# A graph kernel on one core: two gathered chunks split by one instruction instead of two

**Profile.** The page is one execution under the profiler, slowest core; times in us unless marked ns, Lnnn a source line. Parts: engine busy times, 40 slices in busy tenths (PEclk is TensorE's granted clock), DMA queues, the critical chain, the costliest instruction groups (busy, mean ns, idle before and its releaser), DMA issues.

```text
span 2343.0 us, 35392 instructions
## 1 busy us (share of the span) xinstructions
PE 1925.8 (82%) x6448; PEld 1104.3 (47%) x6449; DVE 1515.0 (65%) x3191; ACT 1226.4 (52%) x2402; POOL 1762.0 (75%) x1725
## 2 busy tenths in 40 slices
PE   3888888889889888888848788887887887887877
PEld 2555555545555555555524444444444444444443
DVE  4677776767767777776745555665665665665654
ACT  2555555555546555554535555555555554555554
POOL 4777777777777777777737777777777777777773
PEclk9899999989898999999979998999999999999989
DMA  5776767777777777777747767777777777777774
GB/s 202 237 227 209 227 211 222 217 214 223 214 219 221 215 220 228 220 221 219 216 123 209 227 213 222 229 227 232 219 225 228 222 227 226 233 226 224 228 230 130
DMA packets 199163, 508.57 MB, mean 217 GB/s; under 512 B 57521, under 2 KB 57521, under 8 KB 198762
## 3 DMA queue, kind: packets, MB, share of 16 engines
q0 software_dynamic: 129360, 424.14, 59.4%
q1 hardware_dynamic: 69786, 84.25, 11.7%
HBM read 469.86 MB, written 38.40 MB: 217 GB/s over the span
## 4 chain that ended last, share of the span: by engine, by line
DMA 28%; issue 23%; POOL 20%; PE 14%; DVE 7%; ACT 6%; POOLq 2%; ACTq 0%; DVEq 0%; SPq 0%
POOL rows L370 19%; DMA rows<-x,idx 14%; DMA rows<-h,idx 13%; PE psH L482 6%; DVE low L716 4%; ACT high L533 4%; PE psA L473 4%; PE psA L474 2%; ACT squares L555 1%; POOL idx L378 1%; DVE u L767 1%; DVE ha L757 1%; PE psA L477 1%; POOLq L78 1%; ACT xT L540 1%
## 5 line engine op out<-in xcount | busy, mean ns | idle before, releaser
L716 DVE TENSOR_TENSOR low<-rows,high 128x512 fp32r<-128x512 f32 x1400 | 940.2, 689 | 726.1 <-ACT high L533 723.1
L533 ACT ACTIVATE high<-rows 128x512 fp32r<-128x512 f32 x1400 | 832.6, 622 | 874.1 <-DMA rows<-h,idx 439.2
L370 POOL DMA_INDIRECT rows<-x,idx x808 | 867.3, 1073 | 246.4 <-issue 191.5
L370 POOL DMA_INDIRECT rows<-h,idx x808 | 837.7, 1037 | 283.9 <-issue 216.6
L473 PE MATMUL psA<-high,hot 128*125 128x512 f32 x1400 | 814.4, 582 | 201.1 <-DVE low L716 136.6
L474 PE MATMUL psA<-low,hot 128*125 128x512 f32 x1400 | 580.9, 415 | 0.0
L473 PEld LDWEIGHTS psA<-high,hot 128*125 128x125 f32 x1400 | 278.8, 199 | 581.2 <-issue 307.4
L462 PE MATMUL psC<-ones,hot 128*125 128x2 f32 x800 | 342.3, 428 | 154.5 <-DVE low L716 129.9
L482 PE MATMUL psH<-w,xT 128*125 128x512 f32 x800 | 441.8, 636 | 1.5 <-issue 1.5
L482 PE MATMUL psH<-w,aT 128*125 128x512 f32 x800 | 428.0, 619 | 0.0
L462 PEld LDWEIGHTS psC<-ones,hot 128*125 128x125 f32 x800 | 159.5, 199 | 374.4 <-DVE low L716 212.8
(11 more groups left out here) (83 smaller groups left out, 920.9 us busy)
## 6 DMA issues: line engine op xcount, KB each, us to landing
rows<-x,idx POOLq DMA_INDIRECT x808, 5.7
rows<-h,idx POOLq DMA_INDIRECT x808, 4.7
xs<-x SPq DMA_DIRECT2D x50, 250.0 KB
x<-x1o SPq DMA_DIRECT2D x50, 250.0 KB
h<-h1o SPq DMA_DIRECT2D x50, 250.0 KB
xs<-h SPq DMA_DIRECT2D x50, 250.0 KB
xr<-x SPq DMA_DIRECT2D x50, 250.0 KB
out<-x1o SPq DMA_DIRECT2D x50, 250.0 KB
```

What stands on the lines that cost most here:

```text
L370: pool.indirect_dma_start(rows[:, c, :], None, table[L], bass.IndirectOffsetOnAxis(ap=idx[:, k, c:c + 1], axis=0), engine_sem=s_desc).then ...
L533: act.activation(high[:, i % PARTS, :], rows[:, c, :], ACT.Copy).then_inc(s_high, 1)
L716: v.tensor_tensor(low[:, i % PARTS, :], rows[:, c, :], high[:, i % PARTS, :].bitcast(F32), ALU.subtract).then_inc(s_low, 1)
```

**Starting point.**

| What | before |
| --- | --- |
| median of 3 executions | 2341.91 us |
| profiled execution, first to last instruction | 2343.0 us |
| busy PE / DVE / ACT / POOL | 1925.8 / 1515.0 / 1226.4 / 1762.0 us |
| share of the span PE / DVE / ACT / POOL | 82% / 65% / 52% / 75% |
| mean granted TensorE clock, share of full | 0.928 |
| DMA, moved over the span | 508.57 MB, mean 217 GB/s |
| chain that ended last | DMA 28%, issue 23%, POOL 20%, PE 14%, DVE 7%, ACT 6% |

**Computes.**

```python
def _L0_gnn_ref(x, edge_index, w_self, w_neigh, bias, gamma, beta):
    s, d = (edge_index[0], edge_index[1])
    agg = jax.ops.segment_sum(x[s], d, num_segments=n)
    cnt = jax.ops.segment_sum(jnp.ones(s.shape[0], x.dtype), d, num_segments=n)
    agg = agg / jnp.maximum(cnt, 1.0)[:, None]
    h = x @ w_self.T + agg @ w_neigh.T + bias
    ...
    return jax.nn.relu(hn)

x = _layernorm(x + _L0_gnn_ref(...))
x = _layernorm(x + _L1_gnn_ref(...))   # h = layer_norm(x); gathers h, not x
```

**Patch.** Neighbouring chunks of `SPLIT` form pairs: (1,2), (4,5), (6,7), (8,9), (10,11), (12,13), (14,15). ACT waits for both chunks' rows and writes `high` for both by one instruction of 128x1024; DVE does the same for `low`. `s_high` and `s_low` count pairs, and POOL and PE wait for the pair. The 8 buffers become 4 pairs of buffers. The unsplit chunks are 0 and 3 instead of 1 and 4; their number stays two per tile.

```diff
-WHOLE = (1, 4, TAIL)
+WHOLE = (0, 3, TAIL)
 SPLIT = tuple(c for c in range(CH) if c not in WHOLE)
+PAIRS = tuple(SPLIT[i:i + 2] for i in range(0, NS, 2))
+NP = len(PAIRS)
+PAIR = {c: p for p, pair in enumerate(PAIRS) for c in pair}
...
 # POOL, before gathering chunk c of the next tile
-hold(pool, s_low, (t + L * T - 1) * NS + SPLIT.index(c) + 1, s_tick)
+hold(pool, s_low, (t + L * T - 1) * NP + PAIR[c] + 1, s_tick)
...
 # PE, before the products of chunk c
-pe.wait_ge(s_low, n * NS + SPLIT.index(c) + 1)
+pe.wait_ge(s_low, n * NP + PAIR[c] + 1)
...
 # ACT
-n, i = t + L * T, SPLIT.index(c)
+n, i = t + L * T, PAIR[c]
+slot = 2 * i % PARTS
 act.wait_ge(s_row[c], 16 * (n + 1))
+act.wait_ge(s_row[c + 1], 16 * (n + 1))
 wait(act, s_used, last_in_slot(n, i))
-act.activation(high[:, i % PARTS, :], rows[:, c, :], ACT.Copy).then_inc(s_high, 1)
+act.activation(high[:, slot:slot + 2, :], rows[:, c:c + 2, :], ACT.Copy).then_inc(s_high, 1)
...
 # DVE
-v.wait_ge(s_high, n * NS + i + 1)
-v.tensor_tensor(low[:, i % PARTS, :], rows[:, c, :], high[:, i % PARTS, :].bitcast(F32),
+v.wait_ge(s_high, n * NP + i + 1)
+v.tensor_tensor(low[:, slot:slot + 2, :], rows[:, c:c + 2, :], high[:, slot:slot + 2, :].bitcast(F32),
                 ALU.subtract).then_inc(s_low, 1)
```

More of the change, by code:

```diff
@@ L110, in last_in_slot @@
 def last_in_slot(n, i):
[L112 to L115, removed]
+    if 2 * i >= PARTS:
+        return n * MAIN + PAIRS[i - PARTS // 2][1] + 1
+    last = max(q for q in range(NP) if q % (PARTS // 2) == i)
+    return (n - 1) * MAIN + PAIRS[last][1] + 1
 def build(nc, x, src, dst, wT, vecs, consts, out, h1, x1, sums):
@@ L582, in period @@
                     for c in range(MAIN):
-                        if chunks and c in SPLIT:
+                        if chunks and c in SPLIT and c == PAIRS[PAIR[c]][0]:
                             split(t, k, c)
@@ L803, in period @@
                                 one_hots(t, k, c // GROUP)
-                            if c in SPLIT:
+                            if c in SPLIT and c == PAIRS[PAIR[c]][0]:
                                 split(t, k, c)
```

**After the run.** New time over old: 1.0694, so slower.

The changed kernel took 2511.77 us (median of 4 executions, 2503.28 to 2519.68). The kernel before, run beside it, took 2348.34 us (4 executions). The ratio is 1.0694, with a 95% interval of 1.0649 to 1.0739: 163 us slower, far outside the predicted range.

What follows compares the result with a forecast made beforehand. The prediction took POOL's queue to set the kernel's pace. From 2342 us it added 3 for the layer ends and took off 9 for shorter gathers, giving 2336 us, with a range of 2308 to 2366.

Steps and rivals of the forecast that it cites:

- POOL sets the pace, and has no wait to lose: On POOL's queue: the 0.28 to 0.29 us between instructions are its own bookkeeping; it hardly ever waits for a split chunk.
- the pair's waits: At PE: a pair's first chunk comes later, hidden by slack except at two layer ends, 1 to 2 us each, about +3.
- DVE's instruction: On DVE: one instruction for a pair takes 1.2 to 1.3 us, saving 50 to 100 us of DVE time, off POOL's path.
- the price of a gather's stretch: On POOL: gathers' excess of about 170 us, if it comes from DVE's activity, shrinks with 5% less of that, -9 us.
- the strongest way to be slower: On POOL: longer DVE instructions hold gathers longer, 0.025 us each, +40 us, 2382 us; chance of over 1% slower 0.17.

**Why the prediction was wrong.**

**The main cause.** A gather on POOL that begins while DVE runs an instruction with two SBUF inputs is held until that instruction ends. The change made this instruction 1.227 us long instead of 0.689 us, and POOL's queue of gathers sets the pace of the kernel. The mean gather went from 1.073 and 1.037 us in the two layers to 1.166 and 1.136 us, which over 808 gathers each is 154.7 of the 158.5 us that the span grew. With only DVE's instruction cut back into two of 128x512, and everything else of the change left in, the kernel took 2348.8 us against 2511.8 us, and 2348.3 to 2355.1 us before (medians of two sets of executions).

**Right: POOL sets the pace, and has no wait to lose.** The prediction read from busy time and instruction counts that only 0.28 to 0.29 us lie between two POOL instructions, and that these are its own. That held: the idle time before all gathers was 530.3 us before and 530.9 us after.

**Right: the pair's waits cost next to nothing.** The prediction gave +3 us for the first chunk of a pair coming late, at the layer ends. From the start of layer 1's last gather to the start of layer 2's first the time grew from 37.8 to 39.3 us, and from the start of the last gather of all to the end it stayed at about 31.4 us. With all waits for pairs kept and DVE's instruction alone cut in two, the kernel was as fast as before.

**Nearly right: DVE's instruction.** Estimated at 1.2 to 1.3 us, it took 1.227 us. DVE's busy time fell by 34 us, less than the forecast 50 to 100 us. The durations of its records fell by 103 us in sum, but records of instructions back to back overlap (the one-hot comparison ends at 1611.75 us in the trace before, the subtraction behind it begins at 1611.66), and time under two records counts once as busy; such overlap was 177 us in all before and 108 us after.

**The step that failed: the price of a gather's stretch.** The prediction took the 170 us by which gathers exceeded 0.95 us to follow DVE's total activity, and gave -9 us for 5% less of it. It is the length of one instruction that counts, twice over: half as many instructions, each longer, catch as many gathers, and each gather caught waits for about half of a longer time. Of 1616 gathers, 422 before and 462 after were let go at the end of a split instruction, and lost 107.0 and 262.0 us against an undisturbed 0.95 us. The term measured +155 us instead of -9. DVE's total activity is not what counts: with the changed kernel's subtraction cut into four of 128x256, DVE was busy for 1610.6 us against 1515.0 before, and the kernel took 2336.6 us.

The profile of the kernel before would have given the size. The split kept DVE busy for 940.2 of 2343 us, a share of 0.40; a gather that begins at random in it waits for half of 0.689 us, so 0.138 us on average. With 700 instructions of 1.227 us the share is 0.37 and the half 0.61 us, so 0.225 us. The difference, 0.087 us over 1616 gathers, is an estimate of +140 us. It is good for the difference only: the traces show less lost in both kernels (0.066 and 0.162 us per gather). A part of that is that a held gather needs only 0.82 us once it is let go, not 0.95, so it loses 0.13 us less than it is held; with that taken off, the estimates are 0.091 and 0.180 us.

The prediction did name this mechanism as the strongest way to be slower, with +40 us, but the 0.025 us per gather in it were not worked out from any row; 0.096 us were measured. It also misread the one example it had. The gather of 1.43 us was put beside three subtractions in a row; in fact it was held by the one-hot comparison before them (1611.06 to 1611.75 us) and was let go 0.82 us before its end, while the subtractions ran on.

**Which DVE instructions hold.** In a run where DVE read only the rows (low then held the rows themselves, not the rest), an instruction of 1.217 us held nothing that could be seen, gathers fell to 1.000 and 0.980 us and the time to 2224.5 us, 5.5% under the kernel before. That it is the second SBUF operand and not the operation shows beside it in the same run: none of 13 gathers was held that began well inside (0.09 us or more after its start, 0.2 us or more before its end) a `tensor_tensor` with one operand in PSUM and one in SBUF, and all of 141 were that began as far inside one with both in SBUF. The Trainium skill, "SBUF — State Buffer", section "Who interferes with whom", says that a DVE instruction with two SBUF inputs contends with a GpSimd instruction that reads SBUF. The Trainium skill, "SBUF — State Buffer", section "SBUF: two separate sides", says that whichever of the two starts first has the shared ports for its whole length and blocks the other fully. The traces agree on the DVE side: all 636 held gathers after the change end 0.82 us after a DVE instruction, and the kernel took 2511.8 us with two inputs against 2224.5 us with one. That it is the gather's read of its indices that is blocked was not tried here. The Trainium skill, "SBUF — State Buffer", section "Who interferes with whom", also tells of a probe in which `tensor_tensor` did not stall a DMA; for the indirect DMAs of this kernel the measurement says otherwise.

**Not the cause.** With ACT's instruction alone cut in two, and the wait for the second chunk's rows put behind its first half, the kernel took 2534.7 us, so neither ACT's long instruction nor its wait for both chunks explains the loss. The granted TensorE clock fell from 0.928 to 0.895, but PE does not set the pace: its idle time before the split chunks' products grew from 201.1 to 249.7 us, as the chunks come more slowly. No run changed the clock by itself.

**What to carry to other kernels.**

When GpSimd issues the gathers and is the pace-setter, look at what DVE reads, not at how busy DVE is: fewer and longer DVE instructions with two SBUF inputs save DVE time and cost GpSimd time. Merge instructions on an engine only after asking which other engine begins its work inside them, and price that, per gather, as the share of time they cover times half the length of one (here an estimate of +140 us, against +155 measured). To see it, line up the end of each unusually long GpSimd record with the ends of DVE's records; a constant distance gives it away.

**What the runs showed of the hardware.**

- A held gather ended 0.82 us after the end of a DVE instruction; one alone takes 0.95 us. After the change, all 636 gathers over 1.0 us matched such an end within 0.04 us, and so did all 639 before.
- What holds is a second operand in SBUF. Over all six traces no gather was held that began well inside a `tensor_tensor` with one operand in PSUM (25 gathers, 0.94 to 0.95 us each), and all 1985 that began well inside a two-input split instruction were.
- A gather that began at most 0.04 us after DVE's instruction was not held. Where DVE had been idle before the split instruction, that was so for all 15 such gathers after the change, and DVE's instruction took 1.27 us on average instead of 1.23; all 38 that began 0.05 to 0.2 us after it were held. The changed kernel's timeline has this pair, with DVE's record longer than usual (1.26 against 1.23 us):

```profile
1630.87 1.26 DVE L722 TENSOR_TENSOR low<-rows,high 128x1024 fp32r<-128x1024 f32 x1
1630.88 0.94 POOL L373 DMA_INDIRECT rows<-h,idx  x1 [0.30 <-issue]
```

- A gather can be held through several DVE instructions in a row. The longest of the kernel before (2.89 us, from 612.55 us) began inside a norm step with two SBUF inputs, was held past it, a one-hot comparison and a subtraction, and was let go after the norm step behind them:

```profile
612.07 0.75 DVE L757 SCALAR_TENSOR_TENSOR ha<-hg,rstd,vec 125x512 f32<-125x512 f32 x1
612.55 2.89 POOL L370 DMA_INDIRECT rows<-x,idx  x1 [0.30 <-issue]
612.73 0.68 DVE L698 TENSOR_TENSOR hot<-cst,key 128x512 fp32r<-128x512 f32 x1
613.33 0.68 DVE L716 TENSOR_TENSOR low<-rows,high 128x512 fp32r<-128x512 f32 x1
613.93 0.68 DVE L767 SCALAR_TENSOR_TENSOR u<-ha,xs 125x512 f32<-125x512 f32 x1
```
